# A DLRM tower on one core: indices of the one-hot tables loaded into all partitions instead of spread by matmul

### What does this kernel compute?

```python
e = jnp.stack([tbl_0[ids[:, 0]], tbl_1[ids[:, 1]], ..., tbl_25[ids[:, 25]]], axis=1)   # 512 x 26 x 128
sd = jnp.einsum('bfd,bd->bf', e, dense)
ss = jnp.einsum('bfd,bgd->bfg', e, e)
iu, ju = jnp.triu_indices(26, k=1)
z = jnp.concatenate([dense, sd, ss[:, iu, ju]], axis=1)
h = jnp.concatenate([z, dense], axis=1)                  # 512 x 607
h = jnp.maximum(h @ W_top1 + b_top1, 0.0)                # 607 x 512
h = jnp.maximum(h @ W_top2 + b_top2, 0.0)                # 512 x 256
y = h @ W_top3                                           # 256 x 1
```

### What does the change do?

- The matrix that spreads the indices, its memsets, its load, the conversion of the indices and the 11 small matmuls are gone.
- Each one-hot table's row of 512 indices is loaded into all 128 partitions, one load of 256 KB for each table, three buffers; ScalarE adds the negative first row of each partition while it converts.
- The weights' loads, which stood between the loads of the tables from the seventh on, come after the last table; VectorE waits for the first of them alone, and the others are waited for ahead of the first layer.
- TensorE begins with 44 warming matmuls instead of 29 and three times 6; VectorE's order within the first table is six comparisons, split, two comparisons, split.

```diff
-ID_ROWS = 32
+RAW_BUFFERS = 3
-    WARMING = 29
-    WARMING_BETWEEN = 6
+    WARMING = 44
...
+            def load_ids(i):
+                if i >= RAW_BUFFERS:
+                    sp.wait_ge(ids_relative, i - RAW_BUFFERS + 1)
+                sp.dma_start(ids_b[:, i % RAW_BUFFERS, :], onehot_ids[i, :].partition_broadcast(128)
+                             ).then_inc(ids_loaded[i % RAW_BUFFERS], 16)
...
             sp.dma_start(gather_idx[:, :, :], gather_ids).then_inc(gather_ids_loaded, 16)
-            sp.dma_start(spread_f[0:ID_ROWS, :], spread).then_inc(spread_loaded, 16)
             for n, (first, last) in enumerate(parts(0)):
                 load_rows(0, first, last, first_loaded[n])
+            load_ids(1)
             load_table(1)
+            load_ids(2)
             load_table(2)
+            load_ids(3)
             sp.dma_start(ident[:, :], identity).then_inc(ident_loaded, 16)
-            load_table(3)
-            load_table(4)
-            sp.dma_start(denseT[:, :], dense_t).then_inc(dense_loaded, 16)
-            load_table(5)
-            for i in range(6, N_ONEHOT):
+            for i in range(TABLE_BUFFERS, N_ONEHOT):
+                if i + 1 < N_ONEHOT:
+                    load_ids(i + 1)
                 load_table(i)
-                if i - 6 < len(MLP_LOADS):
-                    load_weights(i - 6)
+                if i == 4:
+                    sp.dma_start(denseT[:, :], dense_t).then_inc(dense_loaded, 16)
+            sp.dma_start(wd[:, :, :], w_dense).then_inc(wd_loaded, 16)
+            for n in range(len(MLP_LOADS)):
+                load_weights(n)
...
-            for start, end in ((ID_ROWS, 64), (64, 128)):
-                nc.gpsimd.memset(spread_f[start:end, :], 0.0).then_inc(spread_padded, 1)
...
             def relate_ids(i):
-                act.wait_ge(ids_spread, i + 1)
+                act.wait_ge(ids_loaded[i % RAW_BUFFERS], 16 * (i // RAW_BUFFERS + 1))
                 if i >= ID_BUFFERS:
                     act.wait_ge(onehot_ready, onehots_to(i - ID_BUFFERS, CHUNKS[i - ID_BUFFERS] - 1))
-                nc.scalar.copy(ids_h[:, i % ID_BUFFERS, :], relative[i % 2][0:ROW_PARTS, :]).then_inc(ids_relative, 1)
+                nc.scalar.activation(ids_h[:, i % ID_BUFFERS, :], ids_b[0:ROW_PARTS, i % RAW_BUFFERS, :], ACT.Identity,
+                                     bias=first_row[:, 0:1]).then_inc(ids_relative, 1)
...
-            act.dma_start(ids_i[:, :], onehot_ids).then_inc(onehot_ids_loaded, 16)
+            act.dma_start(ids_b[:, 0, :], onehot_ids[0, :].partition_broadcast(128)).then_inc(ids_loaded[0], 16)
+            act.dma_start(first_row[:, :], row_base).then_inc(rows_loaded, 16)
...
-                        dve.wait_ge(mlp_loaded, MLP_LOADED)
+                        dve.wait_ge(wd_loaded, 16)
...
-            for n in range(2):
-                make_onehot(0, half(0) * n, half(0) * (n + 1))
-                split_low(0, n)
+            make_onehot(0, 0, half(0) + 2)
+            split_low(0, 0)
+            make_onehot(0, half(0) + 2, CHUNKS[0])
+            split_low(0, 1)
...
-                    if 0 < t < N_ONEHOT - IDS_AHEAD:
-                        spread_ids(t + IDS_AHEAD)
...
-                        pe.wait_ge(mlp_loaded, MLP_LOADED)
                         pe.wait_ge(weights_added, 1)
...
+                        if t == 0:
+                            pe.wait_ge(mlp_loaded, MLP_LOADED)
...
             warm(WARMING)
-            for i in range(IDS_AHEAD):
-                spread_ids(i)
-                warm(WARMING_BETWEEN)
```

More of the change, by code:

```diff
@@ L51, with dlrm_tower @@
 PAIR_COPIES += [(0, 1, 8, 5, 3, 14), (3, 0, 19, 1, 4, 23), (3, 0, 5, 1, 4, 7), (1, 0, 14, 1, 4, 19)]
-def dlrm_tower(nc, gather_ids, onehot_ids, spread, tables, dense_t, w_pairs, w_dense, small, w2, identity,
+def dlrm_tower(nc, gather_ids, onehot_ids, row_base, tables, dense_t, w_pairs, w_dense, small, w2, identity,
                out):
@@ L89, in dlrm_tower @@
         ident = sb("ident", [128, 128])
-        ids_i = sb("ids_i", [ID_ROWS, BATCH], I32)
-        ids_f = sb("ids_f", [128, BATCH], F16)
-        spread_f = sb("spread_f", [128, N_ONEHOT * ROW_PARTS], F16)
+        ids_b = sb("ids_b", [128, RAW_BUFFERS, BATCH], I32)
+        first_row = sb("first_row", [ROW_PARTS, 1])
         ids_h = sb("ids_h", [ROW_PARTS, ID_BUFFERS, BATCH], F16)
@@ L116, in dlrm_tower @@
         banks = [dots[:, 8 * i:8 * (i + 1), :].rearrange("p a b -> p (a b)") for i in range(4)]
-        relative = banks[2:4]
         selected = [banks[0], banks[1], hidden[0].rearrange("p a b -> p (a b)")]
@@ L130, in dlrm_tower @@
         ident_loaded = sem("ident_loaded")
-        spread_loaded = sem("spread_loaded")
-        onehot_ids_loaded = sem("onehot_ids_loaded")
+        rows_loaded = sem("rows_loaded")
+        ids_loaded = [sem(f"ids_loaded{i}") for i in range(RAW_BUFFERS)]
+        wd_loaded = sem("wd_loaded")
         first_loaded = [sem(f"first_loaded{i}") for i in range(2)]
@@ L139, in dlrm_tower @@
         zeros_ready = sem("zeros_ready")
[L140 to L143, removed]
         ids_relative = sem("ids_relative")
@@ L213, in placed_by @@
             return sum(batch_placer(b) == engine for b in range(n))
-        MLP_LOADS = [(smalls[:, :], small), (wd[:, :, :], w_dense), (w2s[:, :, :], w2)]
+        MLP_LOADS = [(smalls[:, :], small), (w2s[:, :, :], w2)]
         MLP_LOADS += [(wp[:, c:last, :], w_pairs[:, c:last, :]) for c, last in ((0, 2), (2, PAIR_CHUNKS))]
@@ L371, in step @@
                                          bias=b2s[:, 0:1]).then_inc(h2_ready[0], 1)
-            act.dma_start(ids_i[:, :], onehot_ids).then_inc(onehot_ids_loaded, 16)
+            act.dma_start(ids_b[:, 0, :], onehot_ids[0, :].partition_broadcast(128)).then_inc(ids_loaded[0], 16)
+            act.dma_start(first_row[:, :], row_base).then_inc(rows_loaded, 16)
             act.wait_ge(zeros_ready, 1)
             nc.scalar.activation(warmed[:, :], zeros[:, :], ACT.Identity)
-            act.wait_ge(onehot_ids_loaded, 16)
-            nc.scalar.copy(ids_f[0:ID_ROWS, :], ids_i[:, :]).then_inc(ids_converted, 1)
+            act.wait_ge(rows_loaded, 16)
             for i in range(IDS_AHEAD):
@@ L435, in _ @@
             nc.vector.memset(zeros[:, :], 0.0).then_inc(zeros_ready, 1)
-            for first, last in ((ID_ROWS, 64), (64, 128)):
-                nc.vector.memset(ids_f[first:last, :], 0.0).then_inc(ids_padded, 1)
-            for n in range(2):
-                make_onehot(0, half(0) * n, half(0) * (n + 1))
-                split_low(0, n)
+            make_onehot(0, 0, half(0) + 2)
+            split_low(0, 0)
+            make_onehot(0, half(0) + 2, CHUNKS[0])
+            split_low(0, 1)
             for s in STEPS:
@@ L448, in cols @@
                 return slice(128 * m, 128 * (m + 1))
[L450 to L460, removed]
             def warm(count):
@@ L489, in step @@
                     last.then_inc(table_selected, 1)
-                    if t == 0:
-                        spread_ids(IDS_AHEAD)
                 elif kind == "table":
@@ L528, in step @@
                         pe.wait_ge(dense_placed, 1)
-                        pe.wait_ge(ids_relative, N_ONEHOT)
                         pe.wait_ge(table_placed, N_ONEHOT)
@@ L634 @@
     padded = np.concatenate([w1, np.zeros((1, HIDDEN1), w1.dtype), bias])
-    spread = np.zeros((ID_ROWS, N_ONEHOT * ROW_PARTS), np.float16)
-    for i in range(N_ONEHOT):
-        spread[i, ROW_PARTS * i:ROW_PARTS * (i + 1)] = 1.0
-        spread[N_ONEHOT, ROW_PARTS * i:ROW_PARTS * (i + 1)] = np.arange(0, -ONEHOT_ROWS[i], -CHUNKS[i])
+    row_base = np.arange(0, -ROW_PARTS * CHUNKS[0], -CHUNKS[0], dtype=np.float32).reshape(ROW_PARTS, 1)
+    assert len(set(CHUNKS)) == 1
     order = np.arange(BATCH).reshape(-1, 2, TILE // 4).transpose(0, 2, 1).reshape(-1)
     ids = ids[order]
-    onehot_ids = np.zeros((ID_ROWS, BATCH), np.int32)
-    onehot_ids[0:N_ONEHOT] = ids[:, ONEHOT_TABLES].T
-    onehot_ids[N_ONEHOT] = 1
     arrays = {
         "gather_ids": ids[:, GATHERED_TABLES].reshape(TILES, TILE, N_GATHERED).transpose(1, 0, 2),
-        "onehot_ids": onehot_ids,
-        "spread": spread,
+        "onehot_ids": ids[:, ONEHOT_TABLES].T,
+        "row_base": row_base,
         "dense_t": np.asarray(inputs["r_dense_features"]).T,
@@ L663 @@
     out = nc.dram_tensor("out", (1, BATCH), mybir.dt.float32, kind="ExternalOutput").ap()
-    dlrm_tower(nc, aps["gather_ids"], aps["onehot_ids"], aps["spread"], [aps[f"tbl_{f}"] for f in range(FEATURES)], aps["dense_t"], aps["w_pairs"], aps["w_dense"],
+    dlrm_tower(nc, aps["gather_ids"], aps["onehot_ids"], aps["row_base"], [aps[f"tbl_{f}"] for f in range(FEATURES)], aps["dense_t"], aps["w_pairs"], aps["w_dense"],
                aps["small"], aps["w2"], aps["identity"], out)
```

### What does the profiler show before the change?

One profiled execution on the slowest core, in us unless ns is written; L12 is line 12 of the kernel. 1 busy time (PEld: TensorE's weight loads), 2 busy tenths in 40 slices (PEclk: granted clock), 3 DMA queues, 4 the chain that ended last, 5 costly groups with the idle time before them and its releaser, 6 DMA issues.

```text
span 142.9 us, 2729 instructions
## 1 busy us (share of the span) xinstructions
PE 109.3 (77%) x1078; PEld 95.2 (67%) x1078; DVE 72.4 (51%) x192; ACT 64.1 (45%) x131; POOL 63.4 (44%) x66
## 2 busy tenths in 40 slices
PE   7999999999949984422311102899999999999894
PEld 7768888888837974221011001899999999999892
DVE  1599999999999940000000000075297099308401
ACT  6544797949995961000000000078368056508321
POOL 7877577857875877777777770000000000000000
PEclk9999999999995999555555555589999999999999
DMA  3998856799993212221211220000000000000000
GB/s 94 256 221 228 251 165 198 209 289 271 286 253 112 59 38 55 55 57 55 59 47 46 55 55 18 0 0 7 0 5 0 5 0 0 5 5 0 0 0 1
DMA packets 5031, 12.35 MB, mean 86 GB/s; under 512 B 1726, under 2 KB 1854, under 8 KB 5019
## 3 DMA queue, kind: packets, MB, share of 16 engines
q1 hardware_dynamic: 3050, 8.18, 20.6%
q0 software_dynamic: 1920, 3.94, 10.7%
q10 hardware_dynamic: 48, 0.07, 0.1%
HBM read 12.18 MB, written 0.00 MB: 85 GB/s over the span
## 4 chain that ended last, share of the span: by engine, by line
PE 58%; issue 23%; POOL 8%; DVE 4%; DMA 3%; another core or an unknown queue 1%; ACT 0%
PE dots L540 17%; PE dots L485 9%; POOL rows L274 8%; PE hidden L567 8%; PE hidden L485 6%; DMA rows<-tbl,gather_idx 3%; DVE pairs L387 3%; PE last_layers L464 3%; PE turned L520 2%; PE hidden L584 2%; PE hidden L556 2%; PE last_layers L584 2%; PE last_layers L498 1%; PE turned L567 1%; PE hidden L498 1%
## 5 line engine op out<-in xcount | busy, mean ns | idle before, releaser
L274 POOL DMA_INDIRECT rows<-tbl,gather_idx x60 | 60.7, 1012 | 21.5 <-issue 16.9
L387 DVE COPY pairs<-dots 31x128 f32<-31x128 f32 (+5 forms) x64 | 18.4, 287 | 55.9 <-PE dots L540 54.1
L540 PE MATMUL dots<-embT 128*64 128x54 f32 x512 | 23.9, 238 | 28.3 <-issue 27.1
L540 PEld LDWEIGHTS dots<-embT 128*64 128x64 f32 x512 | 20.6, 151 | 31.7 <-issue 31.5
L314 ACT COPY pairs<-dots 31x128 f32<-31x128 f32 (+5 forms) x64 | 16.1, 252 | 50.4 <-PE dots L540 49.0
L394 DVE TENSOR_SCALAR onehot<-ids_h 125x512 fp32r<-125x512 f16 x88 | 32.4, 428 | 3.7 <-issue 3.7
L485 PE MATMUL dots<-onehot,high 125*128 125x512 f32 (+1 forms) x64 | 22.9, 382 | 0.0
L485 PE MATMUL dots<-onehot,low 125*128 125x512 f32 (+1 forms) x64 | 21.9, 367 | 0.1
L330 ACT CAST high<-table 125x1024 fp32r<-125x1024 f32 (+1 forms) x12 | 11.8, 981 | 10.3 <-DMA table<-tbl 5.0
L402 DVE TENSOR_TENSOR low<-table,high 125x512 fp32r<-125x512 f32 x22 | 15.1, 686 | 0.3
L567 PE MATMUL hidden<-pairs,wp 128*128 128x128 f32 x112 | 13.5, 277 | 0.4 <-DVE pairs L387 0.4
(11 more groups left out here) (54 smaller groups left out, 107.7 us busy)
## 6 DMA issues: line engine op xcount, KB each, us to landing
table<-tbl SPq DMA_DIRECT2D x10, 448.0 KB
wp<-w_pairs SPq DMA_DIRECT2D x2, 512.0 KB
rows<-tbl,gather_idx POOLq DMA_INDIRECT x60
table<-tbl SPq DMA_DIRECT2D x10, 52.0 KB
wd<-w_dense SPq DMA_DIRECT2D x1, 512.0 KB
w2s<-w SPq DMA_DIRECT2D x1, 512.0 KB
table<-tbl SPq DMA_DIRECT2D x2, 224.0 KB
denseT<-dense_t SPq DMA_DIRECT2D x1, 256.0 KB
```

Source lines behind the costliest of these rows:

```text
L274: pool.indirect_dma_start(out=rows[:, t % 2, n, :], out_offset=None, in_=tables[GATHERED_TABLES[n]][:, :], in_offset=bass.IndirectOffsetOn ...
L387: return nc.vector.tensor_copy(dst, src)
L540: last = nc.tensor.matmul(dots[64 * h:64 * (h + 1), g, 0:2 * SLOTS], embT[:, s:s + 2, :].rearrange("p u s -> p (u s)"), embT[:, s:s + 2, 0 ...
```

### How fast was the old version?

| | before |
|---|---|
| median of three runs | 144.9 us |
| profiled execution, its own time | 144.74 us |
| its span in the trace | 142.9 us |
| TensorE matmul busy | 109.3 us (77%) |
| VectorE busy | 72.4 us (51%) |
| ScalarE busy | 64.1 us (45%) |
| GpSimd busy | 63.4 us (44%) |
| DMA traffic | 12.35 MB, mean 86 GB/s |

### Did it help?

Slower: a run takes 0.73% more time than it did.

The changed kernel is slower: 1.0073 times the time of before, 95% interval 1.0053 to 1.0092, or about 1.1 us of 145. The medians of 32 runs each are 146.6 and 144.97 us, 1.6 us apart. The changed kernel's times scatter far more: 145.1 to 149.8 us but for one of 355.5, against 144.1 to 146.0 us before.

The account below looks back on a forecast made before the run. The prediction took GpSimd's row of gathers to set the end, with slack in the table stage; 144.9 - 0.25 - 0.15 us, less a little for luck in the slow block, gave 144.4 us, range 142.9 to 145.8.

Parts of the forecast that it names:

- The end follows the gathers: GpSimd's 60 gathers, the last issued at 84.49 us, set the end; TensorE's last 56 dot products start some 4.7 us later.
- The first gather at about 3.1 us, a gain of 0.2 to 0.3 us: GpSimd's start: without the memset the gather waits only for its indices, landing 2.3 us after issue; all gathers gain.
- The first comparison comes up to 1 us earlier: Start of VectorE's work in the table stage: its first comparison was to start up to 1 us sooner.
- Table 1 comes 0.5 to 1 us later: Table stage: ScalarE already waits 1.88 us for table 1; with the added 256 KB loads it was put 0.5 to 1 us later.
- Moving the weights relieves the middle: Loading 2 MB of weights behind the last table was to relieve the middle and crowd the gathers from about 42 to 52 us.
- All of this stays within the slack before the gathers end: Table stage: the shifts from added loads and moved weights were to fit in its slack before the gathers end.
- counter-case: Added loads hold the table stage back 3 us, gathers wait 1 to 2 us for tables: 146.3 us; slower by over 0.5%: 0.19.
- the sum: Whole kernel: 144.9 - 0.25 - 0.15, less a little for luck in the slow block of dot products, gives 144.4 us.

### Why was the prediction wrong?

144.4 us had been forecast, within 142.9 to 145.8 us, and a slowdown of over 0.5% was held for the least likely outcome; the kernel became 1.1 us slower by the ratio (1.0073 times, 1.0053 to 1.0092), and its median is 146.6 us. The main cause is the DMA traffic of the indices: one row of 2 KB that used to be spread by a matmul is now written to 128 partitions, 256 KB for each of 11 tables, 15.08 MB in all instead of 12.35. It costs in two ways, both through the gathers that GpSimd issues: their own indices land later, so that the row of gathers starts later, and tables arrive later, which holds up the gathers that wait for a table. With ScalarE's first 256 KB load issued 0.6 us later the changed kernel took 1.0020 times the kernel before; with the ten later loads left out as well it took 0.9932 times (0.9905 to 0.9958). An estimate from the differences of the ratios times 145 us (each has an interval of 0.3 to 0.5 us either way): the first load's place costs about 0.8 us and the ten later loads about 1.3 us, while the rest of the change gains about 1.0 us. The medians of all runs give 0.6, 1.3 and 0.3 us. So the cost of the later loads comes out the same either way, and the other two are rough.

- **"The end follows the gathers": right.** From the start of the last gather to the end of the span it is 58.4 us in both traces. With one more memset of 1.3 us ahead of the gathers, the kernel before took 1.0111 times its time. In the experiments' traces the stretch from the last gather to the end is 57.7 to 60.0 us.
- **"The first gather at about 3.1 us, a gain of 0.2 to 0.3 us": the step that failed first.** The memset did go, but the landing time of the gathers' indices, 2.3 us, was carried over from the old profile, although the diff puts a 256 KB load on the other queue at the same moment (both issued at 0.74 us). They landed after 3.7 us, and the first gather began at 4.73 instead of 3.44 us. With the 256 KB load issued at 1.33 us it began at 3.07 us, as forecast, but the eighth gather then waited 1.6 us more for table 0, so that the early start was nearly used up there. The Trainium skill, "DMA: Bandwidth & Descriptors", section "Queues, rings and completion order", says that each DMA engine takes turns between the queue rows for which it has work, so a load on ScalarE's queue does not run beside one on SyncE's for free. The late landing agrees with that; that 0.4 to 0.6 us of distance is enough to avoid most of it is seen in the runs with the 256 KB load issued at 1.19 and 1.33 us, where the indices landed after 2.0 to 2.2 us.
- **"The first comparison comes up to 1 us earlier": wrong.** It comes 1 us later, at 6.35 instead of 5.36 us: ScalarE needs the 256 KB and the first rows, and waited for them until 5.59 us. It is the 256 KB that hold it, as with the small load of the first rows left out it still waited until 5.47 us. What the matmul and the copy had taken is less than what the longer load takes. TensorE stood idle for 1.6 us, its granted clock fell to 0.63 on average from 7 to 11 us, and table 0 ended at 14.84 us, 4 us later. With 62 warming matmuls table 0 ran at full clock, and the kernel took 1.0153 times the kernel before, so giving the clock back gained nothing by itself.
- **"Table 1 comes 0.5 to 1 us later": nearly right.** It was 1.11 us.
- **"Moving the weights relieves the middle": wrong in sum.** 2 MB of weights left the middle, but the indices took their place: the DMA share from 20 to 40 us rose from 0.85 to 1.02. The loads of the indices also came denser than counted: five of the 256 KB loads were issued by 9.21 us, where four had been counted for the first 12 us.
- **"All of this stays within the slack before the gathers end": wrong as a reason for safety.** In the profiled execution it nearly held, since the gathers themselves were late: one gather waited 0.15 us more for table 0. But with the same later traffic put into the kernel before, the first gather at 3.44 us as ever, seven gathers waited for a table, with 7.3 us of idle time ahead of them where 0.3 us each is the rule (2.9 us more idle time over all gathers, since two of the usual long pauses fell away), the last one started 3.2 us later, and the time was 1.0129 times that of before. The slack was read from the one execution before, and nothing was charged for each later table arriving behind the one ahead of it. The counter-case named in the prediction, tables that hold gathers and 146.3 us, was closer to the truth than the sum.

So the two delays lie one behind the other, and taking away the first uncovers the second. Starting the gathers early while table 0 came late (ScalarE's loads waiting for the gathers' indices) made it worse: the eighth gather waited 5.94 us for table 0 and the kernel took 1.0273 times the kernel before. Not settled: why in the changed kernel without the load of the first rows (1.0276 times the kernel before) and in the one with 62 warming matmuls a gather waited 3.1 to 3.7 us for table 6, and in the changed kernel's own trace none did; what the changed kernel's longer runs, up to 149.8 us, waited for, as only one of 146.59 us left a trace; and whether the ten loads cost by their bytes or also by the waits ahead of them on SyncE's queue.

### What carries over to other kernels?

A load that copies one row into all partitions is paid for by what it writes: where the DMA share is already 0.85, 256 KB for each stage in place of one small matmul (0.38 us in its record, and pipelined with its neighbours) is a bad trade, even if the matmul's engine looks like the busy one. When a diff adds a load in the first microsecond, price anew the landing of every small load issued beside it, above all of the one that starts the longest row of work, and issue that one first by some tenths of a microsecond. Slack against a second limit has to be read as a race: how much later may each table come before a gather waits for it, and does one late table make the next one late.

### What was not expected of the hardware?

- A load of 30 KB landed 2.2 us after issue with a 256 KB load issued 0.44 us behind it on another queue, 2.0 to 2.1 us with 0.6 us between them, 3.7 to 4.1 us with that load issued together with it (both at 0.74 us), 2.3 us with a load of 64 KB issued together with it (the kernel before), and 1.7 us with no load on the other queue.
- From 7 to 40 us the DMA engines' share is full (1.02 to 1.06) at 240 to 257 GB/s in the changed kernel. The Trainium skill, "DMA: Bandwidth & Descriptors", section "Specifications", gives about 358 GB/s as the limit of one core's HBM; for this mix of 2 KB rows, tables and 512 B gathers the measured figure is the one to plan with. It is not a fixed limit, though: from 47 to 51 us, behind the issue of the weights' loads, the same trace has 383 GB/s at a share of 1.04, above the page's figure.
- Between about 57 and 90 us TensorE gets through the dot products only in bursts of a few, in the kernel before and after and in every variant, and runs freely 5.0 to 6.2 us after the last gather has started, in all eleven traces. What holds it was not examined.
